# Where VectorE splits the next expert's weights, when it does the router's arithmetic, and one wait of GpSimd

## The chip, the cores and the metric

One core of one Trainium2 chip runs the whole program. The metric is the device time of one execution in microseconds (us), as the median of the runs. TensorE is PE in the profile, VectorE is DVE, ScalarE is ACT, GpSimd is POOL and SyncE, which issues the DMAs here, is SP.

## The reference, cut to what matters

```python
x = layernorm(x + attn(x, ...))            # 8 x 256 tokens of 512 features, causal, 16 heads
x = layernorm(x + xattn(x, ctx_2048, ...)) # attention over the heads of each token
x = layernorm(x + ffn(x, ...))

def ffn(x):                                # T = 2048 tokens
    scores = softmax(x @ gate_weight.T)    # 64 logical experts
    topk_w, topk_idx = top_k(scores, 6)
    w_dense = zeros.at[..., topk_idx].add(topk_w)
    flat = w_dense[:, inv_mapping]         # (T, 8 experts, 8 masks)
    scalar = flat.sum(-1)
    soft = softmax(where(flat == 0, -1e9, flat), axis=-1)
    def fused_linear(x, W, qa, qb, scale, w):
        b = einsum(einsum(x, qa), qb)      # rank 8 for each of 8 masks
        return x @ W.T + scale * einsum(b, w)
    def expert(..., w):                    # 8 of them, dense over all tokens, I = 352
        xe = x + w @ muW.T
        gate = silu(fused_linear(xe, gW, ...)); up = fused_linear(xe, uW, ...)
        return fused_linear(gate * up, dW, ...)
    y = einsum(experts, scalar)
    sh = silu(x @ sh_gate_W.T) * (x @ sh_up_W.T) @ sh_down_W.T   # shared, 704 wide
    return y + sh
```

## The kernel before

The program does the self-attention, then the attention over heads, then the feed-forward part, in which the change lies (function `experts`). There the shared expert is cut into two halves of 352, so that ten "experts" e = 0 to 9 follow one another: e = 0 and 1 are the shared halves, e = 2 to 9 the routed ones (`routed`, f = e - 2). Each goes over all 2048 tokens in four blocks of 512 (tb = 0 to 3). `it` = 4e + tb counts the blocks. e = 3 to 8 are one hardware loop, the others are written out.

Every product is in three passes: each operand is split into a rounded high part and a low part (`raw - high`), and PE adds high x high, high x low and low x high. ACT makes the high parts (`copy`), DVE the low ones (`sub`). That holds for the tokens (XH, XL), the hidden layer (HH, HL) and for each expert's weights, which SP loads in raw form: three tiles of gate and up weights (`gu_raw`, split by `gu_split(e, j)` into GUH, GUL), the down weights (`dw_split(e)`: DWH, DWL) and for routed experts the low-rank ones (MUS, QA, QB, QD, DB). GpSimd multiplies `qb_raw` and `db_raw` with their scales before they are split.

In a block PE computes, in order: for routed experts the low-rank product `qa_ps`; three steps j = 0, 1, 2 over the hidden tiles in the order MADE = (2, 0, 1), each into one of two pairs of PSUM banks; in a routed block, behind j = 0, the next block's token shift (`XE`); then the down product, whose four row groups DVE adds into `xtok` (`add_rows`). In a shared block there are only two banks for these rows (`y_ps`): group 2 starts when DVE has added group 0. In a routed block there are four. DVE's own order in a block is: for routed blocks `low` and its three splits SL, U2, G2; for each j the product h and its split HL, after j = 0 of a routed block the four sums `xe`; then XL of the next block (`next_low`) mixed with `add_rows`. The next `qa_ps` waits for all four XL and for the first row group added.

The last block of an expert (tb = 3, `turn`) also splits the weights of the next one: gate and up tiles j = 0 and 1 behind the same j, QB at its end. Gate and up tile j = 2, the down weights and DB are split by DVE at the start of the next expert's first block, between G2 and the first h; QD behind j = 1 of it. SP loads in one order for each expert: three `gu_raw`, `dw_raw`, mu, qa, qb with its scale, qd, db with its scale, each when the former content has been split.

The router's arithmetic on DVE is spread over the shared blocks by `route(e, tb, j)`, called behind HL of each j, and with j = NI = 3 at the end of the block: `less_maximum`, `ranked` (sums, reciprocals and eight searches for the largest 8), `picked`, `shares`, `softened`, `soft_low`, for each half h of the tokens. All engines run in order and hand over by semaphores.

GpSimd's two multiplications for expert e + 1 are in block tb = 2 of expert e, behind a wait for G2 of that block when e is routed.

Of the kernel before, what the change touches and what calls it, by code (L numbers as in the profile page):

```python
# [7 lines left out]
F32, F32R = mybir.dt.float32, mybir.dt.float32r  # L8
AX_X = mybir.AxisListType.X

P = 128
# [1176 lines left out]
def experts(nc, A, landing, ident, x2T, xtok, scal, soft_f, soft_hl):  # L1188
# [3 lines left out]
    with ExitStack() as ctx:  # L1192
# [86 lines left out]
        def over_experts(eng, body):  # L1279
            body(0, False, False)  # L1280
            body(1, False, True)
            body(2, True, True)
            with eng.Fori(3, 1 + NF) as e:
                body(e, True, True)
            body(1 + NF, True, None)
# [110 lines left out]
        @block.gpsimd  # L1396
        def _(pool):
            nc.gpsimd.memset(qb_raw[:], 0.0).then_inc(pool_consts, 1)
            nc.gpsimd.memset(mu_raw[:], 0.0).then_inc(pool_consts, 1)
            nc.gpsimd.memset(ws[:].bitcast(F32), 0.0).then_inc(pool_consts, 1)  # L1400
            nc.gpsimd.memset(half[:], -0.5).then_inc(pool_consts, 1)
            nc.gpsimd.iota(row_i[:], pattern=[[0, 1]], base=0, channel_multiplier=1).then_inc(pool_consts, 1)
            pool.wait_ge(pool_consts, 5)

            def body(e, routed, nxt):
                f = e - 2
                for tb in range(NB):
                    if nxt and tb == NB - 2:

                        if routed:  # L1410
                            pool.wait_ge(gu2_rdy, 3 * (f * NB + tb) + 3)
                        pool.wait_ge(l_qb, 80 * (f + 2))
                        nc.gpsimd.tensor_tensor(qb_raw[:], qb_raw[:], qb_scale[:], ALU.mult).then_inc(qb_scaled, 1)  # L1413
                        pool.wait_ge(l_db, 48 * (f + 2))
                        nc.gpsimd.tensor_tensor(db_raw[:], db_raw[:], db_scale[:], ALU.mult).then_inc(db_scaled, 1)
                    if nxt is None:
                        pool.wait_ge(ve_rdy, tb + 1)
                        nc.gpsimd.tensor_tensor(rstd[:], ve[:], half[:], ALU.pow).then_inc(rstd_rdy, 1)
            over_experts(pool, body)
# [146 lines left out]
        def _(dve):  # L1566
# [84 lines left out]
            def route(e, tb, j):  # L1651

                it = e * NB + tb
                if it < NB and j == 0:
                    logits_in(tb)
                if (it, j) == (1, 0):
                    less_maximum(0)
                if (it, j) == (1, NI):
                    ranked(0)
                if (it, j) == (2, 0):  # L1660
                    picked(0)
                if (it, j) == (3, 1):
                    shares(0)
                if (it, j) == (3, NI):
                    softened(0)
                if (it, j) == (4, 1):
                    less_maximum(1)
                if (it, j) == (4, NI):
                    soft_low(0, 0)
                    ranked(1)  # L1670
                if (it, j) == (5, 0):
                    soft_low(0, 1)
                    picked(1)
                if (it, j) == (6, 0):
                    shares(1)
                if (it, j) == (6, NI):
                    softened(1)
                if (it, j) in ((7, 1), (7, 2)):
                    soft_low(1, j - 1)
# [29 lines left out]
            def body(e, routed, nxt):  # L1709
# [4 lines left out]
                for tb in range(NB):  # L1714
# [6 lines left out]
                    if routed:  # L1721
# [9 lines left out]
                        sub(G2[KR:P, :], low[0:KR, :], G2[0:KR, :].bitcast(F32)).then_inc(gu2_rdy, 1)  # L1731
                        if nxt is None and tb >= 1:
                            block_stats(e, tb - 1)
                    if tb == 0 and not (isinstance(e, int) and e == 0):
                        gu_split(e, NI - 1)
                        dw_split(e)
                        if routed:
                            dve.wait_ge(lr_hi, 5 * f + 5)
                            sub(DWL[LT:P, NI - 1, :], db_raw[LT:P, :], DWH[LT:P, NI - 1, :].bitcast(F32))
                            sub(DBB[32:2 * 32, :], db_raw[0:32, :], DBB[0:32, :].bitcast(F32)).then_inc(w_db, 1)  # L1740
                    if turn and nxt:
                        dve.wait_ge(lr_hi, hi + 2)
                        sub(QAL[:], qa_raw[:], QAH[:].bitcast(F32)).then_inc(w_qa, 1)
# [15 lines left out]
                    for j, tile in enumerate(MADE):  # L1759
                        b, M = slot(tb, j), ITILES[tile]  # L1760
                        dve.wait_ge(silu_rdy, NI * s + j + 1)
                        if tile < NI - 1:
                            nc.vector.tensor_tensor(h[:, b, :], pair[b][1][:], sg[:, b, :], ALU.mult).then_inc(h_rdy, 1)  # L1763
                        else:
                            nc.vector.tensor_tensor(h[0:UW, b, :], pair[b][1][0:UW, :], h[0:UW, b, :], ALU.add).then_inc(tail_sum, 1)  # L1765
                            nc.vector.tensor_tensor(h[UW:LT, b, :], pair[b][0][LT:P, :], sg[LT:P, b, :], ALU.mult)
                            dve.wait_ge(tail_sum, s + 1)
                            nc.vector.tensor_tensor(h[0:UW, b, :], h[0:UW, b, :], sg[0:UW, b, :], ALU.mult).then_inc(h_rdy, 1)  # L1768
                        dve.wait_ge(hh_rdy, NI * s + j + 1)
                        sub(HL[0:M, tile, :], h[0:M, b, :], HH[0:M, tile, :].bitcast(F32)).then_inc(hl_rdy, 1)  # L1770
                        if not routed:
                            route(e, tb, j)
                        if routed and j == 0:
                            next_sum(range(KC))
                        if routed and tb == 0 and j == 1:
                            M = ITILES[-1]
                            dve.wait_ge(lr_hi, 5 * f + 4)
                            sub(QD[:, 0:NI - 1, KR:P], qd_raw[:, 0:NI - 1, :], QD[:, 0:NI - 1, 0:KR].bitcast(F32))
                            sub(QD[0:M, NI - 1, KR:P], qd_raw[0:M, NI - 1, :], QD[0:M, NI - 1, 0:KR].bitcast(F32)).then_inc(w_qd, 1)
                        if nxt is None and tb >= 1 and j == 1:  # L1780
                            block_norm(tb - 1)
                        if turn and j < NI - 1:
                            gu_split(e + 1, j)
# [20 lines left out]
                    if routed:  # L1804
                        next_low(0)
                        dve.wait_ge(qd_done, n + 1)
                        dve.wait_ge(gu2_rdy, 3 * n + 3)
                        nc.vector.tensor_tensor(low[KR:P, :], qd_ps[0:KR, :], wrep[0:KR, tb % 2, :], ALU.mult).then_inc(lowd_rdy, 1)
                        nc.vector.tensor_tensor(lowd[KR:P, :], qd_ps[KR:P, :], wrep[KR:P, tb % 2, :], ALU.mult).then_inc(qd_read, 1)
                        dve.wait_ge(lowd_rdy, n + 1)  # L1810
                        dve.wait_ge(qd_read, n + 1)
                        nc.vector.tensor_tensor(lowd[KR:P, :], low[KR:P, :], lowd[KR:P, :], ALU.add).then_inc(lowd_sum, 1)
                        dve.wait_ge(lowd_sum, n + 1)
                        dve.wait_ge(d_hi, 2 * n + 1)
                        sub(HL[LT:P, NI - 1, :], lowd[LT:P, :], HH[LT:P, NI - 1, :].bitcast(F32)).then_inc(d_rdy, 1)
                        dve.wait_ge(d_hi, 2 * n + 2)
                        sub(DL[0:32, :], lowd[2 * 32:LB, :], DL[2 * 32:LB, :].bitcast(F32)).then_inc(d_rdy, 1)
                        for k in range(1, KC):
                            next_low(k)
                        for i in order(routed):  # L1820
                            add_rows(i)
                    else:
                        next_sum((0, 1))
                        next_low(0)
                        add_rows(0)
                        next_low(1)
                        add_rows(1)
                        next_sum((2, 3))
                        next_low(2)
                        next_low(3)  # L1830
                        add_rows(2)
                        add_rows(3)
                        route(e, tb, NI)
                    if nxt is None and tb == NB - 1:
                        block_stats(e, tb)
                        block_norm(tb)
                    if turn and nxt:
                        dve.wait_ge(lr_hi, hi + 3)
                        sub(QBL[:], qb_raw[:, 0:2 * I - UW], QBH[:, 0:2 * I - UW].bitcast(F32))
                        sub(QBH[:, 2 * I:], qb_raw[:, 2 * I - UW:], QBH[:, 2 * I - UW:2 * I].bitcast(F32)).then_inc(w_qb, 1)  # L1840
            over_experts(dve, body)

        @block.tensor
# [328 lines left out]
```

## Time and profile before

| | |
|---|---|
| time, median of 3 runs | 1901.31 us (1899.83 to 1904.71) |
| the profiled execution: time, span | 1899.83 us, 1897.9 us |
| PE busy | 1763.2 us (93%) |
| DVE, ACT, POOL busy | 1238.2, 710.4, 266.2 us |
| mean granted clock of PE | 0.965 |
| shared experts, e = 0 and 1 | about 621 to 845 us of the span |
| routed experts, e = 2 to 9 | about 845 to 1890 us |

In a line of the timeline stand the start, the duration, the engine, the line of the code, the operation, its output and input tiles with shapes, the number of instructions merged into the line, and in brackets the engine's idle time before it with what ended it. Lines 1423 and 1567 are the helpers `copy` and `sub`, so the tile names tell one split from another.

### The profile page before, as it was taken

How to read it: one execution, taken by the hardware profiler on the slowest of the kernel's cores; microseconds unless marked ns; L12 is line 12 of the kernel's file. 1: busy time of each engine (PE TensorE's matmuls, PEld its weight loads, DVE VectorE, ACT ScalarE, POOL GpSimd, SP SyncE). 2: the span in 40 equal slices, each digit the busy share in tenths (PEclk: the TensorE clock that was granted, in tenths of full speed). 3: DMA queues.
4: the chain of work that ended last, by engine and by line, in shares of the span. 5: the costliest groups of instructions: out<-in, count | busy, mean ns of one | idle time of the engine just before them, and what ended most of it. 6: DMA issues, size and time to landing. Idle time of an engine off the chain costs nothing.

```text
span 1897.9 us, 37020 instructions
## 1 busy us (share of the span) xinstructions
PE 1763.2 (93%) x14528; PEld 1448.6 (76%) x14528; DVE 1238.2 (65%) x1943; ACT 710.4 (37%) x1492; POOL 266.2 (14%) x237
## 2 busy tenths in 40 slices
PE   4888877799996999999999999999999999999997
PEld 3777765688885777878888888888888888888886
DVE  3667764668775556676676675665756766756776
ACT  4454542212121435353343343433433433434331
POOL 1444542534332000000000000000000000000000
PEclk8889988899998899999999999999999999999999
DMA  4111220100000203012020030020120200300011
GB/s 153 52 38 47 61 66 17 63 13 11 22 0 1 95 1 84 22 54 57 14 80 21 7 93 7 14 85 8 42 56 13 78 21 7 93 7 13 7 50 45
DMA packets 51082, 76.65 MB, mean 40 GB/s; under 512 B 9152, under 2 KB 27712, under 8 KB 50240
## 3 DMA queue, kind: packets, MB, share of 16 engines
q1 hardware_dynamic: 51008, 75.62, 13.3%
q8 instruction: 52, 0.85, 0.2%
q14 instruction: 22, 0.18, 0.0%
HBM read 68.78 MB, written 6.82 MB: 40 GB/s over the span
## 4 chain that ended last, share of the span: by engine, by line
PE 63%; DVE 2%; issue 2%; ACT 1%; POOLq 0%; POOL 0%; DVEq 0%
PE pair L1849 9%; PE pair L1850 9%; PE pair L1851 9%; PE y_ps L1849 3%; PE y_ps L1851 3%; PE y_ps L1850 3%; PE qa_ps L1849 3%; PE qa_ps L1851 3%; PE qa_ps L1850 3%; PE pair L1986 2%; PE pair L1977 2%; PE pair L1976 1%; PE pair L1985 1%; PE qd_ps L2053 1%; PE qd_ps L2054 1%
## 5 line engine op out<-in xcount | busy, mean ns | idle before, releaser
L1849 PE MATMUL pair<-XH,GUH 128*128 128x512 f32 x800 | 313.4, 392 | 0.0
L1850 PE MATMUL pair<-XL,GUH 128*128 128x512 f32 x800 | 312.3, 390 | 0.0
L1851 PE MATMUL pair<-XH,GUL 128*128 128x512 f32 x800 | 312.3, 390 | 0.0
L1849 PEld LDWEIGHTS pair<-XH,GUH 128*128 128x128 f32 x800 | 150.5, 188 | 32.3
L1851 PEld LDWEIGHTS pair<-XH,GUL 128*128 128x128 f32 x800 | 150.4, 188 | 32.2
L1850 PEld LDWEIGHTS pair<-XL,GUH 128*128 128x128 f32 x800 | 150.5, 188 | 31.6
L1413 POOL TENSOR_TENSOR qb_raw<-qb_raw,qb_scale 128x704 f32<-128x704 f32 x8 | 13.6, 1704 | 1057.7 <-DVE G L1567 923.4
L372 ACT ACTIVATE p<-scores_ps,nm 128x128 f32<-128x128 f32 (+1 forms) x256 | 104.1, 433 | 103.2 <-DVE nm L457 103.2
L1763 DVE TENSOR_TENSOR h<-pair,sg 128x512 f32<-128x512 f32 x80 | 55.2, 690 | 131.9 <-ACT sg L1512 130.2
L1423 ACT ACTIVATE HH<-h 128x512 fp32r<-128x512 f32 (+1 forms) x120 | 75.9, 633 | 170.5 <-DVE h L1768 94.0
L1567 DVE TENSOR_TENSOR HL<-h,HH 128x512 fp32r<-128x512 f32 (+1 forms) x120 | 83.4, 695 | 83.9 <-ACT HH L1423 83.9
L1512 ACT ACTIVATE sg<-pair 128x512 f32<-128x512 f32 x80 | 47.9, 598 | 221.1 <-PE pair L1977 197.6
L303 POOL TENSOR_TENSOR p<-p,rinv 128x512 f32<-128x512 f32 x64 | 103.3, 1614 | 173.3 <-DVE rinv L463 173.3
L1849 PE MATMUL y_ps<-DWH,HH 128*128 128x512 f32 (+1 forms) x288 | 115.2, 400 | 5.0 <-DVE xtok L1802 2.3
L1850 PE MATMUL y_ps<-DWL,HH 128*128 128x512 f32 (+1 forms) x288 | 113.1, 393 | 0.0
L1851 PE MATMUL y_ps<-DWH,HL 128*128 128x512 f32 (+1 forms) x288 | 113.1, 393 | 0.0
L471 DVE STREAM_TRANSPOSE PB<-p 128x512 f32<-128x512 f32 x64 | 62.4, 975 | 62.0 <-PE rest_ps L643 41.0
L1765 DVE TENSOR_TENSOR h<-pair,h 64x512 f32<-64x512 f32 x40 | 27.3, 683 | 106.3 <-ACT h L1423 106.0
L1423 ACT ACTIVATE SH<-low 128x512 fp32r<-128x512 f32 x32 | 20.3, 633 | 190.8 <-DVE low L1725 190.2
L1567 DVE TENSOR_TENSOR XL<-xe,XH 128x512 fp32r<-128x512 f32 x128 | 82.7, 687 | 1.2
L1423 ACT ACTIVATE XH<-xe 128x512 fp32r<-128x512 f32 x128 | 70.1, 617 | 4.5 <-DVE xe L1756 4.5
L1849 PEld LDWEIGHTS y_ps<-DWH,HH 128*128 128x128 f32 (+1 forms) x288 | 54.1, 188 | 22.4 <-DVE xtok L1802 6.3
(337 smaller groups left out, 4186.5 us busy)
## 6 DMA issues: line engine op xcount, KB each, us to landing
gu_raw<-in_gu SPq DMA_DIRECT2D x20, 512.0 KB, 3.8
wrep<-soft_f SPq DMA_DIRECT2D x64, 128.0 KB
dw_raw<-in_dw SPq DMA_DIRECT2D x10, 512.0 KB, 4.6
xT_raw<-in_xT SPq DMA_DIRECT2D x8, 512.0 KB, 4.1
x_raw<-in_x SPq DMA_DIRECT2D x8, 512.0 KB, 3.7
VR<-v_rows SPq DMA_DIRECT2D x32, 128.0 KB, 2.6
out<-xtok SPq DMA_DIRECT2D x4, 1024.0 KB, 4.3
gu_raw<-in_gu SPq DMA_DIRECT2D x10, 384.0 KB, 3.1
```

Source lines behind the costliest of these rows:

```text
L303: nc.gpsimd.tensor_tensor(probs[:, u], probs[:, u], rinv[:, u, 4 * unit:4 * unit + 4].unsqueeze(2).to_broadcast([P, KV, keys]), ALU.mult). ...
L372: done = nc.scalar.activation(probs[:, u, kv, :], s_ps[:, kv, unit * S:unit * S + keys], ACT.Exp, bias=nm[:, u, n:n + 1], accum_out=sums[: ...
L471: nc.vector.transpose(turned[:, g], probs[:, u].rearrange("p v (c j) -> p (v c) j", j=32)).then_inc(pb_rdy, 1)
L1423: copy = lambda out, src: nc.scalar.activation(out, src, ACT.Copy)
L1512: nc.scalar.activation(sg[:, b, :], pair[b][0][:], ACT.Silu).then_inc(silu_rdy, 1)
L1567: sub = lambda out, a, b: nc.vector.tensor_tensor(out, a, b, ALU.subtract)
L1763: nc.vector.tensor_tensor(h[:, b, :], pair[b][1][:], sg[:, b, :], ALU.mult).then_inc(h_rdy, 1)
L1849: mm(out, wh, xh, start=first, stop=False)
L1850: mm(out, wh, xl, start=False, stop=False)
L1851: return mm(out, wl, xh, start=False, stop=last)
L1977: last = mm(pair[b][c][:], QBL[:, cols], S2[:], start=False, stop=True)
L1986: last = mm(pair[b][1][:], GUH[j][:, k, P:2 * P], XH[:, k, :], start=k == 0, stop=k == KC - 1 and not routed)
```

## The change

GpSimd no longer waits for G2 before it scales. Four pieces of the router (`ranked` and `softened`, for both halves, and `soft_low(0, 0)`) move from the end of their block to behind HL of j = 2. On DVE, `gu_split` of the third gate and up tile and the split of QD move to the end of the turn, behind QB; `dw_split` and the split of DB move behind j = 0 of the next expert's first block. The orders of ACT, PE and SP are not edited.

```diff
@@ gpsimd, body @@
                     if nxt and tb == NB - 2:
-                        if routed:
-                            pool.wait_ge(gu2_rdy, 3 * (f * NB + tb) + 3)
                         pool.wait_ge(l_qb, 80 * (f + 2))
@@ vector, route @@
-                if (it, j) == (1, NI):
+                if (it, j) == (1, 2):
                     ranked(0)
...
-                if (it, j) == (3, NI):
+                if (it, j) == (3, 2):
                     softened(0)
...
-                if (it, j) == (4, NI):
+                if (it, j) == (4, 2):
                     soft_low(0, 0)
                     ranked(1)
...
-                if (it, j) == (6, NI):
+                if (it, j) == (6, 2):
                     softened(1)
@@ vector, body @@
-                    if tb == 0 and not (isinstance(e, int) and e == 0):
-                        gu_split(e, NI - 1)
-                        dw_split(e)
-                        if routed:
-                            dve.wait_ge(lr_hi, 5 * f + 5)
-                            sub(DWL[LT:P, NI - 1, :], ...)
-                            sub(DBB[32:2 * 32, :], ...).then_inc(w_db, 1)
...
-                        if routed and tb == 0 and j == 1:
-                            dve.wait_ge(lr_hi, 5 * f + 4)
-                            sub(QD[:, 0:NI - 1, KR:P], ...)
-                            sub(QD[0:M, NI - 1, KR:P], ...).then_inc(w_qd, 1)
+                        if tb == 0 and j == 0 and not (isinstance(e, int) and e == 0):
+                            dw_split(e)
+                            if routed:
+                                dve.wait_ge(lr_hi, 5 * f + 5)
+                                sub(DWL[LT:P, NI - 1, :], ...)
+                                sub(DBB[32:2 * 32, :], ...).then_inc(w_db, 1)
...
                         add_rows(2)
                         add_rows(3)
-                        route(e, tb, NI)
...
+                    if turn:
+                        gu_split(e + 1, NI - 1)
+                    if turn and nxt:
+                        dve.wait_ge(lr_hi, hi + 4)
+                        sub(QD[:, 0:NI - 1, KR:P], ...)
+                        sub(QD[0:M, NI - 1, KR:P], ...).then_inc(w_qd, 1)
```

## Rows read from the trace of the kernel before

**Rows 1.** Stretch, length, busy PE, PEld, DVE, ACT, POOL (count), clock, DMA.
```profile
883.99:916.63 32.64, 32.64 (x144) 26.40 (x143) 19.42 (x29) 10.74 (x18) 1.85 (x2) 1.00 0.03 10
...
981.89:1014.51 32.62, 32.62 (x144) 26.37 (x143) 22.30 (x35) 10.76 (x18) 0.00 (x0) 1.00 0.38 98
```

**Rows 2.** Waits of PE from 617 us on: total, times, longest.
```profile
PE y_ps L1849 <- DVE xtok L1802: 2.3, 2, 1.4
PE y_ps L1849 <- DVE HL L1567: 1.9, 2, 1.0
```

**Rows 3.** Timeline of DVE, end of block it = 1.
```profile
673.52 0.69 DVE L1802 TENSOR_TENSOR xtok<-y_ps,xtok 128x512 f32<-128x512 f32 x1 [0.47 <-PE y_ps L1851]
...
679.35 0.68 DVE L1612 TENSOR_REDUCE col<-ex 128x8 f32<-128x512 f32 x1
...
681.03 1.11 DVE L1616 MAX8 top<-ext 128x8 f32<-128x64 f32 x8
```

**Rows 4.** Timeline of PE, end of block it = 1.
```profile
674.26 0.50 PE L1849 MATMUL y_ps<-DWH,HH 96*128 96x512 f32 x1
```

**Rows 5.** Timeline of DVE, end of it = 3 and block it = 4.
```profile
737.86 0.68 DVE L1642 TENSOR_REDUCE col<-ex 128x64 f32<-128x512 f32 x1
...
739.77 1.22 DVE L1567 TENSOR_TENSOR GUL<-gu_raw,GUH 128x1024 fp32r<-128x1024 f32 x1
...
747.93 0.69 DVE L1763 TENSOR_TENSOR h<-pair,sg 128x512 f32<-128x512 f32 x1 [0.77 <-ACT sg L1512]
...
756.30 1.18 DVE L1567 TENSOR_TENSOR HL<-h,HH 128x512 fp32r<-128x512 f32 x1 [0.70 <-ACT HH L1423]
```

**Rows 6.** Timeline of DVE, first block of expert 3 (974 to 1006 us).
```profile
976.64 0.69 DVE L1725 TENSOR_TENSOR low<-qa_ps,wrep 128x512 f32<-128x512 f32 x1 [0.81 <-PE qa_ps L1851]
...
980.20 1.23 DVE L1567 TENSOR_TENSOR GUL<-gu_raw,GUH 128x1024 fp32r<-128x1024 f32 x1
981.34 1.81 DVE L1567 TENSOR_TENSOR DWL<-dw_raw,DWH 128x1024 fp32r<-128x1024 f32 x2
...
984.60 0.68 DVE L1765 TENSOR_TENSOR h<-pair,h 64x512 f32<-64x512 f32 x1
...
990.53 0.68 DVE L1763 TENSOR_TENSOR h<-pair,sg 128x512 f32<-128x512 f32 x1
991.91 0.69 DVE L1567 TENSOR_TENSOR HL<-h,HH 128x512 fp32r<-128x512 f32 x1 [0.70 <-ACT HH L1423]
...
1002.94 1.90 DVE L1567 TENSOR_TENSOR XL<-xe,XH 128x512 fp32r<-128x512 f32 x3
1004.87 0.75 DVE L1799 SCALAR_TENSOR_TENSOR xtok<-qa_ps,sf,xtok 128x512 f32<-128x512 f32 x1
```

**Rows 7.** Timeline of ACT, the same block: the last step ahead of the first h.
```profile
983.14 0.60 ACT L1423 ACTIVATE h<-pair 64x512 f32<-64x512 f32 x1
```

**Rows 8.** Timeline of PE, the same block: three starts that wait for DVE's results.
```profile
980.81 0.40 PE L1995 MATMUL pair<-SH,QBH 128*128 128x512 f32 x1
...
995.45 0.39 PE L1849 MATMUL y_ps<-DWH,HH 128*128 128x512 f32 x1
...
1006.13 0.40 PE L1849 MATMUL qa_ps<-XH,QAH 128*128 128x512 f32 x1
```

**Rows 9.** Timeline of POOL: db of expert 2, then qb of expert 3.
```profile
755.64 1.28 POOL L1415 TENSOR_TENSOR db_raw<-db_raw,db_scale 128x512 f32<-128x512 f32 x1
914.78 1.70 POOL L1413 TENSOR_TENSOR qb_raw<-qb_raw,qb_scale 128x704 f32<-128x704 f32 x1 [157.85 <-DVE G L1567]
```

**Rows 10.** SP's issues in the first block of expert 3.
```profile
988.98 0.45 SPq L1325 DMA_DIRECT2D qb_scale<-in_gu_scale  x1
993.10 0.38 SPq L1327 DMA_DIRECT2D qd_raw<-in_qd  x1
...
995.49 0.44 SPq L1332 DMA_DIRECT2D db_scale<-in_d_scale  x1
```

**Rows 11.** The view by tile, qb_scale: from issue to landing, four loads.
```profile
DMA to landing us min/median/max: 4.3/4.5/6.2
```

More of the change, by code:

```diff
@@ L1733, in body @@
                             block_stats(e, tb - 1)
-                    if tb == 0 and not (isinstance(e, int) and e == 0):
-                        gu_split(e, NI - 1)
-                        dw_split(e)
-                        if routed:
-                            dve.wait_ge(lr_hi, 5 * f + 5)
-                            sub(DWL[LT:P, NI - 1, :], db_raw[LT:P, :], DWH[LT:P, NI - 1, :].bitcast(F32))
-                            sub(DBB[32:2 * 32, :], db_raw[0:32, :], DBB[0:32, :].bitcast(F32)).then_inc(w_db, 1)
                     if turn and nxt:
@@ L1774, in body @@
                             next_sum(range(KC))
-                        if routed and tb == 0 and j == 1:
-                            M = ITILES[-1]
-                            dve.wait_ge(lr_hi, 5 * f + 4)
-                            sub(QD[:, 0:NI - 1, KR:P], qd_raw[:, 0:NI - 1, :], QD[:, 0:NI - 1, 0:KR].bitcast(F32))
-                            sub(QD[0:M, NI - 1, KR:P], qd_raw[0:M, NI - 1, :], QD[0:M, NI - 1, 0:KR].bitcast(F32)).then_inc(w_qd, 1)
+                        if tb == 0 and j == 0 and not (isinstance(e, int) and e == 0):
+                            dw_split(e)
+                            if routed:
+                                dve.wait_ge(lr_hi, 5 * f + 5)
+                                sub(DWL[LT:P, NI - 1, :], db_raw[LT:P, :], DWH[LT:P, NI - 1, :].bitcast(F32))
+                                sub(DBB[32:2 * 32, :], db_raw[0:32, :], DBB[0:32, :].bitcast(F32)).then_inc(w_db, 1)
                         if nxt is None and tb >= 1 and j == 1:
@@ L1840, in body @@
                         sub(QBH[:, 2 * I:], qb_raw[:, 2 * I - UW:], QBH[:, 2 * I - UW:2 * I].bitcast(F32)).then_inc(w_qb, 1)
+                    if turn:
+                        gu_split(e + 1, NI - 1)
+                    if turn and nxt:
+                        M = ITILES[-1]
+                        dve.wait_ge(lr_hi, hi + 4)
+                        sub(QD[:, 0:NI - 1, KR:P], qd_raw[:, 0:NI - 1, :], QD[:, 0:NI - 1, 0:KR].bitcast(F32))
+                        sub(QD[0:M, NI - 1, KR:P], qd_raw[0:M, NI - 1, :], QD[0:M, NI - 1, 0:KR].bitcast(F32)).then_inc(w_qd, 1)
             over_experts(dve, body)
```

## The prediction

> **What bounds the kernel now.** I began with the busy time by stretch. A routed block takes 32.6 us and PE is busy through all of it at the full granted clock (2.4 GHz); an ordinary block and the first block of an expert differ by 0.02 us [rows 1]. Then the waits of PE: in the routed experts there is none, and in the shared ones 2.3 us behind `xtok` and 1.9 us behind HL [rows 2]. So nothing that the change frees on DVE or SP can be worth much: 4.2 us is the sum of the listed waits, 0.2% of the time. What is left to ask of each moved piece is whether DVE had room where it now stands. For that I read DVE's timeline beside PE's at the moved places, and last POOL's and SP's.
>
> **The router's pieces move into the one tight place of a shared block.** After HL of j = 2 DVE does XL, then adds row group 0, and PE's group 2 waits for that, as there are two `y_ps` banks. In it = 1 the addition runs from 673.52 to 674.21 and PE goes on at 674.26, so PE is already just behind DVE there; ahead of the addition DVE has 0.47 us to spare [rows 3, 4]. At the end of the block, where the pieces were, DVE's work delays nobody. Work w put in front of XL so costs PE about w - 0.5.
> - `ranked(0)` runs from 679.35 to 682.14, with its closing wait 2.85 us [rows 3]: cost 2.35.
> - `softened(0)` runs from 737.86 to where GUL starts, 739.77, so 1.91 [rows 5]: cost 1.4. It takes the exponentials of ACT, which are not later than XH there. `softened(1)` in it = 6 is the same work: 1.4.
> - In it = 4 `soft_low` (one subtraction of 512 columns, 0.6 in a row of them, as 1.90 for three shows [rows 6]) and `ranked(1)` make 3.45: cost 2.95.
> - Also in it = 4 the down split, 1.81 us [rows 6], now stands ahead of h of j = 1, where DVE had 0.77 to spare [rows 5]: h, `less_maximum`, ACT's exponentials and the last HL come about 1.05 later. PE waits for that HL already. Against it, this HL took 1.18 where others take 0.69, because POOL was at work, and POOL's work moves away from it: net 0.55.
>
> Sum for the shared part: 2.35 + 1.4 + 1.4 + 2.95 + 0.55 = 8.65. Nothing is gained back: PE waits for no router result. Bounds: 0 if I am wrong about who waits, and 11 if every piece costs its full length.
>
> **The moved splits of the routed experts.** At the end of the turn, GUL (1.14) and QD (0.4) stand ahead of `low`, where DVE waited 0.81 [rows 6]: `low`, SL and U2 come 0.75 later. U2's end, one subtraction (0.7) ahead of GUL's start at 980.20, moves from 979.5 to 980.2; PE wants it at 980.81 [rows 8]. Cost 0, with 0.6 left.
> In the first block the first h no longer waits for DVE's splits: ACT is ready at 983.74 [rows 7], so h starts at 983.77 and not 984.60. From there to h of j = 1 DVE has 5.93 us of its own work (984.60 to 990.53), then come the down and DB splits, 981.34 to 984.60, 3.26 us. So h of j = 1 starts at 992.96 and its HL ends 2.07 later (990.53 to 992.60 before), at 995.03. PE's down product wants it at 995.45 [rows 6, 8]. Cost 0, but with only 0.4 left. If that cover were gone, each 0.4 over it would cost 0.4 x 8 = 3.2 us.
>
> **GpSimd's work lands elsewhere.** This is the largest term. SP loads in order, and `dw_raw` of the next expert waits for DWL of this one. DWL now ends at 983.77 + 5.93 + 1.81 = 991.5, where it was 983.15: 8.35 later. With it the scale of qb is issued at 997.3 in place of 988.98 and lands 4.5 later, at 1001.8; qd no longer waits and follows at once, so db_scale is issued 0.6 + 2.4 = 3.0 behind, at 1000.3 [rows 10, 11]. Its own landing time I take as like: 1003.8 to 1004.8. GpSimd was held until block tb = 2, behind G2, where DVE idles; without the wait it starts when the data land, that is on top of DVE's stretch of subtractions: the sum of lowd, HL and DL, some 0.7 each, and three XL, which end at 1004.84. It begins about 1000.7. All of these read two operands from SBUF.
> What such an overlap costs is seen once: POOL's db ran from 755.64 to 756.92, HL started at 756.30 and ended at 757.48, 0.56 behind POOL's end, as if it had only then begun [rows 5, 9]. POOL's op lost nothing. So I take it that the two exclude one another for the length of an instruction. The Trainium skill, page "SBUF — State Buffer", section "SBUF: two separate sides", says the same: an exclusive lock between GpSimd and a DVE instruction with two SBUF inputs, the one that starts first keeps it. By that rule and by the row the sum is the same; a rule of shared bandwidth would halve it.
> Then qb (1.70) takes the gap behind HL, DL comes 1.35 late, db (1.28) takes the next gap and XL comes 1.2 later still: 2.5 in all. The first row group, added by 1005.6 before, is added by 1008.1, and PE wants to go on at 1006.13 [rows 6, 8, 9]: 1.95, and 0.1 for each of one or two restarts (a first matmul after a wait shows 0.50, not 0.39 [rows 4, 8]), so 2.0. That happens for each load of a routed expert out of a routed one: e = 2 to 8, seven times: 14.0 us.
> Bounds: 0 for each, if a waiting GpSimd gets no gap among DVE's subtractions, which stand 0.6 to 0.8 apart; 3.0 - 0.5 + 0.2 = 2.7 if both run in full. If only qb falls on them, 0.95 each, 6.6 in all. I take 2.0, as the gaps are there in the timeline.
> For e = 1, not held before either, the same shift of 6 us puts qb and db on `ranked(1)` and XL of it = 4: between 0 and 3.0, I take 1.0.
>
> **Sum.** 8.65 + 0 + 14.0 + 1.0 = 23.7 us. Against the profiled execution, 1899.83, that is 1923.5; this execution was the fastest of the three and stands 1.5 below their median of 1901.31, so against the median 1925.0. I forecast 1924, 1.2% slower.
>
> **Rivals.**
> - *GpSimd finds no gap, or lands in DVE's idle time.* For it: no row shows a waiting POOL between two DVE subtractions back to back, and 1004.87 on DVE reads PSUM. Against it: the gaps of 0.1 us between HL, DL and XL. Shared part alone: 1901.3 + 8.7 = 1910, with 1.0 for e = 1 up to 1911.
> - *Only one of the two collides.* db_scale lands after XL (later than 1006.5). 1901.3 + 8.7 + 6.6 + 1.0 = 1917.6.
> - *The turns are on the path and gain.* If PE were bound by the first h of an expert, 0.83 for each of nine turns would come back, 7.5 us; with GpSimd harmless that is 1901.3 + 8.65 - 7.5 = 1902.5, no change. It decides only if PE waits between j = 0 and j = 1, and the first block of an expert takes the same 32.62 as the others [rows 1], which speaks against it.
> - *The stall of it = 4 costs the clock.* With 3 to 4 us without work in it = 4, PE could drop to 1.2 GHz for a while. The three matmuls of three passes then take twice their pitch; with the 3 to 4 us lasting as long again this adds 2 to 4: 1928.
> - *The cover of 0.4 in the first block is gone.* Eight times up to 0.8: up to 1930.
>
> **How the numbers follow.** Both collide as summed: 0.60. GpSimd harmless: 0.15. One collision: 0.10. Clock or cover on top: 0.09. No change: 0.04; something else, faster included: 0.02. The likeliest gives 1924. The range must leave out at most 2 in 10: it goes from 1909, the shared part alone, to 1930. A measurement here tells 0.3% (5.7 us) from no change. Slower by more than that: 0.93; within: 0.05; faster: 0.02.
>
> **What would show it.** In the profile after, PE waits behind `xtok` in it = 1, 3, 4 and 6, by 2.4, 1.4, 3 and 1.4, in place of 2.3 in all. Seven blocks tb = 0 (e = 2 to 8) take 34.6 us and the eighth (e = 9), which has no GpSimd work, 32.6. POOL's two instructions start some 20 us behind the first h of an expert, and DL or XL under them take 1.5 to 2 us. U2 ends 0.6 ahead of the low-rank product and HL of j = 1 0.4 ahead of the down product. It is wrong if the routed blocks stay at 32.6, if `y_ps` group 2 does not wait, or if POOL's work lands behind XL.

## The result

The changed kernel took 1931.03 us (median of 4 runs, 1926.62 to 1934.29) against 1901.39 (4 runs, 1899.83 to 1904.71) on the same chip: a ratio of 1.0152, 95% interval 1.0127 to 1.0177, so 1.5% slower. The forecast was 1924 with a range to 1930; the median lies 1.0 us outside it. The profiled execution took 1931.72 us, its span is 1929.7, which is 31.8 more than the 1897.9 before.

First the waits of PE after, from 625 us on (total, times, longest); they answer to [rows 2].

```profile
PE y_ps L1847 <- DVE xtok L1794: 10.7, 5, 3.2
PE qa_ps L1847 <- DVE xtok L1791: 5.2, 7, 1.2
...
PE qa_ps L1847 <- DVE HL L1565: 4.0, 4, 1.1
PE y_ps L1847 <- DVE HL L1565: 1.5, 2, 0.9
PE qd_ps L1871 <- ACT lgT L1421: 1.3, 1, 1.3
PE qa_ps L2030 <- DVE DL L1565: 1.2, 3, 0.4
PE qa_ps L1877 <- ACT tT L1421: 0.9, 1, 0.9
```

Waits behind the shared additions grew from 2.3 to 10.7 us. The lines with `qa_ps` and HL, DL or `xtok` are new, and there are seven of the last: one for each load of a routed expert out of a routed one.

The stretches from the first logits to the first `qa_ps` of e = 2, from there to the last `qa_ps` of e = 9, and the rest, before and then after. The columns are those of [rows 1].

```profile
621.41:842.98 221.57, 216.61 (x965) 172.21 (x965) 129.73 (x242) 91.13 (x141) 2.95 (x2) 0.99 0.17 47
842.98:1854.37 1011.39, 1011.39 (x4404) 817.37 (x4402) 679.46 (x1041) 396.14 (x657) 22.72 (x16) 1.00 0.13 37
1854.37:1897.90 43.53, 31.89 (x139) 25.44 (x137) 25.71 (x50) 8.66 (x14) 2.02 (x2) 0.91 0.13 49
```

```profile
623.16:860.38 237.22, 222.42 (x964) 176.25 (x965) 129.71 (x242) 91.00 (x141) 3.55 (x2) 0.96 0.16 43
860.38:1886.18 1025.80, 1015.33 (x4403) 816.38 (x4402) 695.67 (x1041) 395.81 (x657) 26.74 (x16) 1.00 0.12 37
1886.18:1929.70 43.52, 31.91 (x139) 25.45 (x137) 25.70 (x50) 8.65 (x14) 2.01 (x2) 0.91 0.13 49
```

The routed part gained 14.4 us at full clock; the shared part 15.7, and there the granted clock fell from 0.99 to 0.96. The tail is the same, and the part ahead of 621 us, which the change does not touch, is 1.75 longer. From the starts of the blocks in the two PE timelines:

| part | before | after | more |
|---|---|---|---|
| up to the first logits | 621.4 | 623.2 | 1.75 |
| it = 0 (untouched) | 29.9 | 31.3 | 1.4 |
| it = 1 | 27.25 | 31.03 | 3.8 |
| it = 3 | 30.71 | 33.62 | 2.9 |
| it = 4 | 26.48 | 32.75 | 6.3 |
| it = 6 | 27.43 | 28.79 | 1.4 |
| it = 2, 5, 7 | 79.8 | 79.8 | 0 |
| tb = 0 of e = 2 to 8, each | 32.6 | 34.5 to 34.7 | 7 x 1.95 |
| the blocks behind these, each | 32.6 | 32.7 to 32.8 | 0.1 |
| tb = 0 of e = 9 | 32.6 | 32.6 | 0 |

Now a first block of the routed part after, and the one behind it; they answer to [rows 1].

```profile
993.02:1027.47 34.45, 33.06 (x143) 26.13 (x142) 26.58 (x40) 14.22 (x23) 3.38 (x2) 1.00 0.36 115
1027.47:1060.17 32.70, 32.70 (x142) 26.47 (x143) 19.86 (x30) 10.74 (x18) 0.00 (x0) 1.00 0.03 11
```

DVE in that block; the lines answer to [rows 6].

```profile
996.73 0.68 DVE L1723 TENSOR_TENSOR low<-qa_ps,wrep 128x512 f32<-128x512 f32 x1
...
1003.27 0.68 DVE L1756 TENSOR_TENSOR h<-pair,h 64x512 f32<-64x512 f32 x1 [3.03 <-ACT h L1421]
...
1012.46 0.69 DVE L1754 TENSOR_TENSOR h<-pair,sg 128x512 f32<-128x512 f32 x1
1013.85 0.69 DVE L1565 TENSOR_TENSOR HL<-h,HH 128x512 fp32r<-128x512 f32 x1 [0.70 <-ACT HH L1421]
...
1020.21 0.69 DVE L1804 TENSOR_TENSOR lowd<-low,lowd 64x512 f32<-64x512 f32 x1
1021.02 1.99 DVE L1565 TENSOR_TENSOR HL<-lowd,HH 32x512 fp32r<-32x512 f32 x1
1023.04 0.68 DVE L1565 TENSOR_TENSOR DL<-lowd,DL 32x512 fp32r<-32x512 f32 x1
1023.75 2.88 DVE L1565 TENSOR_TENSOR XL<-xe,XH 128x512 fp32r<-128x512 f32 x3
1026.66 0.75 DVE L1791 SCALAR_TENSOR_TENSOR xtok<-qa_ps,sf,xtok 128x512 f32<-128x512 f32 x1
```

POOL and PE at the same time, from their own timelines; they answer to [rows 8, 9].

```profile
1020.50 1.96 POOL L1411 TENSOR_TENSOR qb_raw<-qb_raw,qb_scale 128x704 f32<-128x704 f32 x1 [128.87 <-DMA qb_scale<-in_gu_scale]
1023.46 1.41 POOL L1413 TENSOR_TENSOR db_raw<-db_raw,db_scale 128x512 f32<-128x512 f32 x1 [1.00 <-DMA db_scale<-in_d_scale]
```

```profile
1014.95 0.39 PE L1847 MATMUL y_ps<-DWH,HH 128*128 128x512 f32 x1
...
1023.06 0.50 PE L1847 MATMUL qa_ps<-DWH,HH 128*128 128x512 f32 x1 [0.98 <-DVE HL L1565]
...
1027.47 0.50 PE L1847 MATMUL qa_ps<-XH,QAH 128*128 128x512 f32 x1 [0.41 <-DVE xtok L1791]
```

HL took 1.99 us in place of 0.69 and ended at 1023.01, 0.55 behind POOL's first instruction; the three XL took 2.88 in place of 1.90. POOL's first instruction itself took 1.96 and not 1.70: it was ready while DVE's sum of lowd (1020.21 to 1020.90) was still running, and by these numbers had to wait for its end. PE stood still twice, first for HL and then for the first row group in `xtok`.

Last, the clock in it = 1: the wait, the 3.4 us behind it, and the rest of the block.

```profile
676.92:679.68 2.76, 0.39 (x3) 0.01 (x1) 2.69 (x12) 0.02 (x1) 0.00 (x0) 0.98 0.00 0
679.68:683.13 3.45, 3.45 (x9) 2.73 (x9) 2.34 (x4) 0.00 (x0) 0.00 (x0) 0.52 0.00 0
683.13:685.45 2.32, 2.32 (x11) 1.88 (x10) 0.69 (x1) 0.00 (x0) 0.00 (x0) 1.00 0.02 7
```

Behind the wait nine matmuls take 3.45 us, then eleven take 2.32: the clock stood at its lower level, 1.2 GHz. The same follows the waits of it = 3 (3.4 us) and it = 4 (6.8 us); the stretches around them:

```profile
741.00:745.00 4.00, 3.94 (x10) 3.17 (x11) 2.43 (x6) 0.00 (x0) 0.00 (x0) 0.57 0.02 4
772.00:779.00 7.00, 6.34 (x16) 5.00 (x17) 4.17 (x6) 0.00 (x0) 1.12 (x1) 0.53 0.02 6
```

### The profile page after: what moved, and what is told of

It is laid out like the page before. It is cut to its first block, busy times and chain, and to the rows that moved or that the text cites. A ratio compares the mean times of both kernels' runs of the same rounds, so it can differ in the third digit from the quotient of the medians.

```text
span 1929.7 us, 37013 instructions
## 1 busy us (share of the span) xinstructions
PE 1775.5 (92%) x14528; PEld 1453.0 (75%) x14528; DVE 1253.9 (65%) x1943; ACT 709.6 (37%) x1492; POOL 270.4 (14%) x237
## 4 chain that ended last, share of the span: by engine, by line
PE 59%; DVE 4%; issue 2%; ACT 1%; DMA 0%; SPq 0%; DVEq 0%; POOLq 0%; POOL 0%
PE pair L1847 9%; PE pair L1849 9%; PE pair L1848 9%; PE y_ps L1847 3%; PE y_ps L1848 3%; PE y_ps L1849 3%; PE qa_ps L1847 3%; PE qa_ps L1849 2%; PE qa_ps L1848 2%; PE pair L1984 2%; PE pair L1975 1%; PE pair L1974 1%; PE pair L1983 1%; PE qd_ps L2051 1%; PE qd_ps L2052 1%
## 5 line engine op out<-in xcount | busy, mean ns | idle before, releaser
L1847 PE MATMUL y_ps<-DWH,HH 128*128 128x512 f32 (+1 forms) x288 | 118.1, 410 | 12.6 <-DVE xtok L1794 10.7
L1756 DVE TENSOR_TENSOR h<-pair,h 64x512 f32<-64x512 f32 x40 | 27.3, 683 | 142.3 <-ACT h L1421 142.3
L1565 DVE TENSOR_TENSOR XL<-xe,XH 128x512 fp32r<-128x512 f32 x128 | 88.9, 735 | 1.2
L1847 PEld LDWEIGHTS y_ps<-DWH,HH 128*128 128x128 f32 (+1 forms) x288 | 55.6, 193 | 30.4 <-DVE xtok L1794 14.4
```

What stands on the lines that cost most here:

```text
L1565: sub = lambda out, a, b: nc.vector.tensor_tensor(out, a, b, ALU.subtract)
L1847: mm(out, wh, xh, start=first, stop=False)
```

## The experiments

The change has three parts, so the first runs make all the combinations: GpSimd's wait gone (P), the router's pieces moved (R), the splits moved (S). A and B are the two outcomes that each expectation sets against one another. Times are medians of 4 to 12 runs (e8: a single one), with the ratio to the kernel before on the same chip; this ratio can differ by 0.1% from the quotient of the two medians. The block lengths come from the profiles. In the routed blocks and most shared ones they repeat within 0.1 us where an experiment leaves a block alone, so they tell more than the times, whose spread has most of its source ahead of the change (below). Three shared blocks do not repeat so well: it = 0 takes 29.8 to 31.3 us, it = 1 with the moved pieces 29.5 or 31.0, and it = 4, in the four profiles that have the changed kernel's shared part untouched (the changed kernel, e1, e8, e9), 32.0 to 33.8.

**e1: R and S, GpSimd held.**

```diff
                     if nxt and tb == NB - 2:
+                        if routed:
+                            pool.wait_ge(gu2_rdy, 3 * (f * NB + tb) + 3)
                         pool.wait_ge(l_qb, 80 * (f + 2))
```

> The changed kernel with GpSimd's wait for G2 back. If GpSimd's multiplications cost the routed part its 14.4 us by shutting DVE out of SBUF (A), the routed blocks all take 32.6 us again and the time falls to about 1917. If the splits themselves are what makes the first block of an expert late (B), those blocks stay at 34.6 and the time at 1931. The shared part keeps its length, as e = 1 was never held.

Measured: 1918.96 us, ratio 1.0079 (1.0062 to 1.0096). All routed blocks take 32.6 us and PE has no wait from 870 us on. Theory A holds: the whole loss of the routed part is GpSimd's work. The splits in their new place cost nothing there. In the shared part it = 4 took 32.0 us where the changed kernel had 32.75, though nothing in it was edited: PE's wait for group 2 was longer (3.6 for 3.2), but the clock was low for 3.4 us and not for 6.8.

**e2: P and S, the router's pieces back.** `softened(0)`, `softened(1)` and `ranked(1)` with `soft_low(0, 0)` go back in the same way as the one that is shown.

```diff
-                if (it, j) == (1, 2):
+                if (it, j) == (1, NI):
                     ranked(0)
...
                         add_rows(3)
+                        route(e, tb, NI)
```

> The changed kernel with the four router pieces at the end of their blocks again. If they make PE's group 2 late and three of these waits also halve the clock (A), it = 1, 3, 4 and 6 lose 2.3, 1.4, 3 and 1.4 of waits and 6 of slow clock, and the time falls by about 14 to 1917. If the slow clock comes from elsewhere (B), it falls by 8 only, to 1923. Routed blocks as in the changed kernel.

Measured: 1913.90 us, ratio 1.0058 (1.0041 to 1.0076). it = 1, 3 and 6 are at 27.2, 30.7 and 27.5 as before, it = 4 at 27.3, and from it = 1 on the clock never falls in the shared part. Against the changed kernel this is 17.1 us by the medians; by the blocks the shared part (620.7 to 843.2 in its own timeline, 222.4 us) is 14.8 shorter, of which 1.4 is in it = 0 and not of the pieces: 13.4 for the 14 that A has. The routed part is 13.5 above before.

**e3: P and R, the splits back.** Against the changed kernel. DB's split follows the lines shown, QD's stands behind j = 1 again.

```diff
-                    if turn:
-                        gu_split(e + 1, NI - 1)
...
+                    if tb == 0 and not (isinstance(e, int) and e == 0):
+                        gu_split(e, NI - 1)
+                        dw_split(e)
...
```

> The changed kernel with the splits of the third gate and up tile, the down weights, DB and QD where they were, the wait of GpSimd still absent. If the late down split is what moves the loads and with them GpSimd's work onto DVE's subtractions (A), that work now runs 8 us earlier in the block, between QD and h of j = 2, where DVE idles: routed blocks 32.6, time about 1916.5. If a free GpSimd costs wherever it lands (B), the first blocks stay over 34 and the time at about 1930.

Measured: 1915.42 us, ratio 1.0073 (1.0050 to 1.0095). Five of the seven first blocks are back at 32.6 to 32.7; those of e = 2 and e = 5 take 33.5 and 33.4. So A holds in the main, but not wholly: a free GpSimd can still hit, see e7.

**e4: the changed kernel with PE kept busy in the three long waits.**

```diff
+                        if e * NB + tb in (1, 3, 4):
+                            pe.wait_ge(*((tok_rdy, 2), None, (flat_rdy, 1), (flat_rdy, 1))[e * NB + tb - 1])
+                            for _ in range({1: 9, 3: 11, 4: 12}[e * NB + tb]):
+                                mm(qd_ps[:], DWH[:, 0, 0:P], HH[:, 0, :], start=True, stop=True)
                         finish(2, MADE, True)
```

> The changed kernel with 9, 11 and 12 matmuls more on PE ahead of row group 2 in it = 1, 3 and 4, into a bank that nobody reads; their results are dropped and the output is the same. If PE's idle time there is what lowers the granted clock (A), the clock stays at 2.4 GHz through the shared blocks, the waits of group 2 stay as they are, and the time falls by 5 to 6 us to about 1925. If the clock falls for another reason (B), the extra matmuls change nothing or add up to 7 us.

Measured: 1924.58 us, 6.5 below the changed kernel (ratio to before 1.0113, 1.0096 to 1.0130). it = 1, 3 and 4 take 29.5, 32.1 and 31.0 in place of 31.0, 33.6 and 32.75, 4.8 together, and from it = 1 on no stretch of the shared blocks runs at the lower clock. In it = 1 and 3 that is the whole loss to the clock. In it = 4 PE would have stood longer here than in the changed kernel: qb fell on a two-operand step of `ranked(1)`, `ext`, which took 1.62 us for 0.69. The eight microseconds from 676 on, first here and then in the changed kernel:

```profile
676.00:684.00 8.00, 7.65 (x34) 5.97 (x33) 6.22 (x17) 0.00 (x0) 0.00 (x0) 1.00 0.01 2
```

```profile
676.00:684.00 8.00, 5.63 (x18) 4.21 (x17) 6.32 (x18) 0.94 (x2) 0.00 (x0) 0.79 0.00 0
```

34 matmuls against 18, of which nine are thrown away, and the block is still shorter. It is PE's standing still that costs the clock, and it costs some 5 us on top of the waits.

**e5: R alone.** The other three conditions are changed likewise, and the call at the end of the block is gone.

```diff
@@ the kernel before @@
-                if (it, j) == (1, NI):
+                if (it, j) == (1, 2):
...
```

> The kernel before with only the router's pieces moved. If the parts add up (A), the waits of 2.3, 1.4, 3 and 1.4 us and the slow clock come as in the changed kernel, and the time is 1901 + 14 = 1915. If the pieces cost what they do only together with the moved splits (B), it stays under 1910.

Measured: 1916.41 us, ratio 1.0061 (1.0043 to 1.0079). The router's pieces cost what they do by themselves, so B is out. The parts do not quite add up, though: over the shared blocks from it = 1 on and the routed part, R alone is 10.3 us above before and P with S (e2) 14.4, where the changed kernel is 28.7 above. Of the 4.0 left, 1.5 is the clock in it = 1, 1.5 is it = 4 (where the clock was low for 3.4 us in e5 and for 6.8 in the changed kernel), and 1.0 is in the routed blocks. In this run and in e3 it = 1 took 29.5 us and not 31.0: the same wait (2.4 us, as in the changed kernel) was this time not followed by the slower clock, while those of it = 3 and 4 were, 3.4 us each. So a wait of that length is sometimes charged and sometimes not.

**e6: S alone.** The splits stand where the change has them; GpSimd's wait and the router are untouched.

```diff
@@ the kernel before, DVE @@
-                    if tb == 0 and not (isinstance(e, int) and e == 0):
-                        gu_split(e, NI - 1)
-                        dw_split(e)
...
```

> The kernel before with only the splits moved and GpSimd still held. If there is cover of 0.4 us for HL and 0.6 for U2 (A), routed blocks take 32.6 us, it = 4 about 0.5 longer: 1901 to 1902. If that cover is not there (B), the first blocks grow by up to 0.8 each, 1905 to 1908.

Measured: 1905.15 us against 1902.65, ratio 1.0012 (0.9999 to 1.0025): no difference that can be told. All routed blocks take 32.6 to 32.7 and it = 4 is 0.9 longer (27.36). The covers of 0.4 and 0.6 us hold.

**e7: P alone.**

```diff
@@ the kernel before, GpSimd @@
-                        if routed:
-                            pool.wait_ge(gu2_rdy, 3 * (f * NB + tb) + 3)
```

> The kernel before with only GpSimd's wait removed. If it is the combination with the late down split that hurts (A), qb is multiplied at once behind QD in DVE's idle time and db over two instructions of DVE that read PSUM: routed blocks 32.6, time 1901. If the wait alone matters (B), first blocks of 33.5 to 34.6 and 1908 to 1915.

Measured: 1904.52 us, ratio 0.9999 (0.9989 to 1.0009). But three first blocks (e = 2, 3 and 5) take 33.2 to 33.4. There db starts 26.6 to 26.9 us into the block, and 25.2 to 25.5 in the others: it lands over a microsecond later, under the sum of lowd; from POOL's and from DVE's timeline of e = 5:

```profile
1268.17 1.29 POOL L1413 TENSOR_TENSOR db_raw<-db_raw,db_scale 128x512 f32<-128x512 f32 x1 [5.84 <-DMA db_scale<-in_d_scale]
```

```profile
1267.86 0.70 DVE L1807 TENSOR_TENSOR lowd<-qd_ps,wrep 64x512 f32<-64x512 f32 x1
1268.66 1.35 DVE L1810 TENSOR_TENSOR lowd<-low,lowd 64x512 f32<-64x512 f32 x1
```

The instruction that reads PSUM keeps its 0.70, the one behind it, with two operands in SBUF, ends at 1270.01, 0.55 behind POOL. So taking the wait out alone costs 1.9 us in this profile, too little for the times to show, and 14 only together with the late down split.

**e8: the changed kernel, db held.**

```diff
                         nc.gpsimd.tensor_tensor(qb_raw[:], qb_raw[:], qb_scale[:], ALU.mult).then_inc(qb_scaled, 1)
+                        if routed:
+                            pool.wait_ge(gu2_rdy, 3 * (f * NB + tb) + 3)
                         pool.wait_ge(l_db, 48 * (f + 2))
```

> The changed kernel with db, not qb, held until G2 of block tb = 2. If each multiplication shuts DVE out for its own length (A), only qb's 1.3 us remain of the delay, less the 0.5 to 0.6 that DVE has to spare: first blocks 33.5 to 33.7, 7 times 1.0 less than in the changed kernel, about 1924. If db landed behind the last XL and cost nothing (B), first blocks stay at 34.6.

Measured: 1927.20 us in a single run, so the blocks decide: first blocks of 33.9 to 34.1, 1.3 above the 32.6, and the blocks behind them 32.65. One multiplication costs 1.3, the second 0.7 to 0.8 more. A had 0.9 to 1.1: qb shuts DVE out for 1.3, and the first thing to be late is HL, for which PE waits 1.0 each time (7.2 us in seven waits), so it had only about 0.3 us to spare there, not the 0.5 of the row group. The second is partly hidden by it, since PE already stands behind.

**e9: the changed kernel, GpSimd under the additions.** `y_added` counts the row groups that DVE has added into `xtok`.

```diff
+                        if routed:
+                            pool.wait_ge(y_added, 4 * NB * e + 1)
                         pool.wait_ge(l_qb, 80 * (f + 2))
```

> The changed kernel with GpSimd held until the first row group of block tb = 0 is added. Its two multiplications then run under DVE's four additions, which read one operand from PSUM and one from SBUF, and end ahead of the next subtraction. If only instructions of DVE with two operands in SBUF are shut out (A), the additions keep their 0.75 and 1.40 us, routed blocks take 32.6 and the time is about 1917. If GpSimd slows every instruction of DVE (B), the additions take up to 3 us longer, first blocks or the ones behind them grow by 1 to 2 us and the time is 1924 to 1931.

Measured: 1918.05 us, ratio 1.0075 (1.0055 to 1.0095), all routed blocks 32.6 to 32.7. POOL's and DVE's timelines in the first block of e = 3:

```profile
1025.33 1.71 POOL L1413 TENSOR_TENSOR qb_raw<-qb_raw,qb_scale 128x704 f32<-128x704 f32 x1 [127.81 <-DVE xtok L1793]
1027.00 1.29 POOL L1415 TENSOR_TENSOR db_raw<-db_raw,db_scale 128x512 f32<-128x512 f32 x1
```

```profile
1025.07 1.40 DVE L1793 SCALAR_TENSOR_TENSOR xtok<-y_ps,sf,xtok 128x512 f32<-128x512 f32 x2
1026.39 0.74 DVE L1793 SCALAR_TENSOR_TENSOR xtok<-qd_ps,sf,xtok 128x512 f32<-128x512 f32 x1
1028.70 0.69 DVE L1725 TENSOR_TENSOR low<-qa_ps,wrep 128x512 f32<-128x512 f32 x1 [1.57 <-PE qa_ps L1851]
```

Neither engine lost anything: 1.71 and 1.29 us, 1.40 and 0.74. So a place among DVE's instructions that read one of their operands from PSUM was free, and the losses of this study all fell on instructions with both operands in SBUF.

**e10: the kernel before, trimmed at its own waits.**

```diff
-                        next_low(0)
                         add_rows(0)
+                        next_low(0)
                         next_low(1)
@@ GpSimd @@
+                        else:
+                            pool.wait_ge(y_added, 4 * (e * NB + tb))
```

> The kernel before with two small things at its few waits: in shared blocks the first row group is added ahead of XL of the next block, and GpSimd's work for the first routed expert is held until the end of block it = 5. If the waits of PE behind the addition in it = 3 and 7 and the long HL of it = 4 are what is left (A), it = 3 and 7 lose 0.6 each and it = 4 loses 0.5: 1.7 us, less than a measurement tells, 1901 against 1902.6. If XL becomes late in its turn (B), the blocks after them start later and the time is 1903 to 1905.

Measured: 1901.36 us against 1901.72, ratio 0.9996 (0.9987 to 1.0005). it = 3, 4 and 7 are 1.3, 0.5 and 0.7 shorter (A had 0.6, 0.5 and 0.6) and PE's waits fall from 4.2 to 1.5 us, but 2.5 us of 1900 is under what the times tell. No version that is faster beyond doubt was found.

## Why the prediction fell short

**The direction and the two mechanisms were right, with details off.** The four pieces make row group 2 late: PE's gaps there grew by 2.3 (it = 1), 1.4 (it = 3), 3.1 (it = 4) and 1.4 (it = 6), where the sum had 2.35, 1.4, 2.95 and 1.4; e2 and e5 show that they do it alone. In it = 4 the down split delays things by 0.5 net (forecast 0.55). By itself, in e6, it costs 0.9: HL is ready sooner for not being lengthened by GpSimd, but XL then waits 0.79 for ACT's XH, where it waited 0.30 before, so the first addition is late all the same and PE's wait ahead of group 2 grows from 0.09 to 0.42. In the changed kernel `soft_low` and `ranked(1)` lie in that wait. GpSimd's two multiplications in the routed part cost 14.4 (forecast 14.0), and e1 gives all of it back. SP waits for DWL, the loads come later by the 8 us computed (the scale of qb is issued 23.8 us into the block, at 1016.84, where it was 15.5), and qb and db meet DVE's subtractions. DVE and GpSimd take turns by whole instructions; the rival that a waiting GpSimd finds no gap is out, as POOL entered behind the sum of lowd at 1021 and again behind DL at 1023.5. The Trainium skill, page "SBUF — State Buffer", section "SBUF: two separate sides", says that whichever of a GpSimd instruction that reads SBUF and a DVE instruction with two SBUF inputs starts first blocks the other until it has ended. The trace agrees, with its 1.99 for 0.69, and so does e9, whose additions have only one such input and lost nothing.

One detail was off, and the total hides it. In three of the seven blocks (e = 5, 6 and 8) qb took the gap behind HL, as forecast. In the other four it came one instruction earlier, and PE stopped first for HL (0.98 in the block shown), which the forecast had not priced, and then only 0.41 for the row group, for which it had 1.95. The blocks take 34.5 to 34.7 us either way. For qb alone the forecast was 0.95 for each expert, and e8 has 1.3.

**The covers held.** U2 and HL of j = 1 are in time: U2 (`U` in the profile) ended at 999.52, 0.8 ahead of PE's low-rank product at 1000.31, where the forecast had 0.6. PE's down product starts at 1014.95, HL ended at 1014.54, 0.4 ahead. It is the 0.4 of the forecast, and e1 and e6 have no wait there.

**The step that failed is the clock.** The prediction took the shared stalls at the price of the waits, and had the clock only as a rival, in one place (it = 4), with a chance below one in ten. So the term stood at nothing in the sum. The clock fell in three places: 1.5 us lost in it = 1, 1.5 in it = 3, 2.7 in it = 4 (block growth less the growth of PE's gaps), 5.7 in all. With PE kept busy in the waits (e4) the blocks are 4.8 shorter, the medians 6.5. The trace of before had the hint, in its attention part:

```profile
134.27:137.51 3.24, 0.00 (x0) 0.03 (x1) 3.06 (x3) 1.37 (x9) 1.82 (x1) 1.00 0.00 0
138.84:142.26 3.42, 3.42 (x192) 3.42 (x178) 0.00 (x0) 0.66 (x4) 0.16 (x1) 0.50 0.00 0
```

PE has no matmul for 3.24 us, and 1.3 us behind that the clock is at its lower level for 3.4. In the shared part the longest wait behind `xtok` was 1.4, and I did not ask what 2.4 to 3.2 would do in each of the four places. The range also ended below one of its own rivals: the cover at eight times 0.8 is 6.4 on 1925.0, so 1931.4 and not 1930.

**A term that depends on where the data land.** For e = 1 the forecast had GpSimd's work at 1.0 in it = 4. In the profile of the changed kernel it lay under `ranked(1)`, most of which reads one operand, and the XL ahead of the addition took 0.90 in place of 0.69: about 0.2 of PE's gap. That was a lucky landing. PE's wait ahead of group 2 is 3.0 us in e3 and e5, where GpSimd works 8 us earlier, 3.2 in the changed kernel, 3.6 in e1 (XL took 1.26), 3.9 in e9 (`ext` took 1.66) and 4.3 in e8 (`ext` took 1.98). So the term is 0.2 to 1.3, and the 1.0 was not too large. The 2.95 for the two pieces themselves is what e3 and e5 show.

**What is not of the change.** In the two profiles 3.15 us lie ahead of it: 1.75 before the first logits and 1.4 in it = 0, where the down weights land later and ACT's logits with them. Over all the profiles of this study the same instructions ahead of the first logits took between 620.7 us (e2) and 629.1 (e1), and the stretches at the lower clock that began within them added to between 123 and 154 us. These 8.4 us match the spread of the times, 1899 to 1909 for one kernel; that the clock makes them is likely, but no run separates it. By parts, 23.0 us of waits were forecast as 23.7, and 5.7 of clock as none. Their sum, 28.7 on the 1901.39 of before, is 1930.1, at the very edge of the range: that the median came out 1.0 beyond it and not just inside is within this spread, that the clock was left out is not.

**What stays open.** Why a wait of 2.4 us in it = 1 was followed by the lower clock in four of six profiles with the moved pieces and unfilled waits, and not in e3 and e5, was not settled. In it = 4 the six differ too, and not by the length of the wait alone: the clock was low for 3.4 us where it fell 0.3 to 0.4 us behind the wait's end (e1, e3, e5; waits of 3.0 to 3.6), and for 6.8 where it fell 0.5 to 2.0 us ahead of it (the changed kernel, e8, e9; waits of 3.2 to 4.3).

## What to carry to other kernels

A wait on a side engine that looks superfluous may be there to keep it out of another engine's way: look in the timeline at which instructions it would fall on, and whether the change beside it moves the data that start it. Work of a busy engine is free only behind the result that the bound engine waits for; put in front of it, it costs its length less the slack in that place. And when a forecast has the bound PE standing still for as long as here, price the clock behind each such place, not only the wait: of the waits in this part those of 1.5 us and less were never followed by the lower clock, that of 2.4 in four profiles of six, those of 2.8 and more in all; 3.4 us of it cost 1.5 us, 6.8 us cost 2.7.

## What the runs showed of the hardware

- Where one of GpSimd's multiplications fell on a DVE instruction with both operands in SBUF, the two did not run together: DVE ended 0.55 us behind the GpSimd instruction in each of three cases (0.56 before, 0.55 after, 0.55 in e7), and GpSimd's 1.70 became 1.76 to 2.25 in the seven first blocks of the changed kernel, where DVE was first. Between back-to-back subtractions of DVE a waiting GpSimd did get its turn (1021 in the block shown).
- PE, at 2.4 GHz through the shared part from it = 1 on, fell to 1.2 GHz for 3.4 or 6.8 us with waits of 2.4, 2.8 and 3.2 us, and did not where the waits were filled with matmuls whose results nobody reads (e4). The fall came between 2.0 us ahead of the wait's end (it = 4 of e8) and 1.7 us behind it (it = 1 and 3 of e1).
- A load that another engine's work starts can shift by over a microsecond from expert to expert in one execution, enough to turn a free place into 0.6 to 0.8 us of wait (e7).
